# Eight cores, six transformer layers: the centring matrix loaded, the key zeroing split, the first loads reordered

## The edit

The centring matrix becomes an input and is the first load on ScalarE's queue. VectorE no longer makes it, and zeroes a quarter of the keys (`k2[:, 1, 0]`) beside its own half; POOL zeroes the other quarter. ScalarE zeroes one block of the values before its first squares instead of two, and four after them instead of three. On SyncE's queue K of the second head half now comes ahead of Q, then windows, the first attention's weights (`wT`) and the vectors, and then V; windows and vectors leave ScalarE's queue. The filler ahead of the first matmul is 5 x 128 columns instead of 3 x 256.

```diff
@@ -39,7 +39,7 @@
 COS_SIN = 2
 SPREADS = 2 * TWIN
 CROSSES = 2
-V2_POOL, V2_EARLY = 3, 2
+V2_POOL, V2_EARLY = 3, 1
 
 
 GUESS = float(0x5F3759DF)
@@ -86,7 +86,7 @@
     first = np.where((r < WINDOW) & (back < WINDOW), MASKED, window)
     windows = np.stack([first, window], 1)
     return {n: np.ascontiguousarray(a, dtype=f) for n, a in
-            {"windows": windows, "identity": np.eye(P)}.items()}
+            {"windows": windows, "identity": np.eye(P), "centring": np.eye(P) - 1.0 / DIM}.items()}
 
 
 def at_least(eng, sem, value):
@@ -96,7 +96,7 @@
 
 
 def layers_kernel(nc, x_d, wqkvT_d, vectors_d, rows_d, wqkv_d, rotary_d, wo_d, w1_d, w2_d,
-                  windows_d, identity_d, out_d):
+                  windows_d, identity_d, centring_d, out_d):
     with ExitStack() as ctx:
         def sb(name, shape, dt=F32):
             return ctx.enter_context(nc.sbuf_tensor(name, shape, dt))
@@ -204,7 +204,7 @@
         mean_set, zeroed, v2_zeroed, copied16 = sems(
             "mean_set zeroed v2_zeroed copied16")
         k2_zeroed, = pairs("k2_zeroed")
-        loaded_rotary, centring_ready, tables_warm = sems("loaded_k_rotary loaded_q_rotary"), sem("centring_ready"), sem("tables_warm")
+        loaded_rotary, loaded_centring, tables_warm = sems("loaded_k_rotary loaded_q_rotary"), sem("loaded_centring"), sem("tables_warm")
         tables_ready = pairs("cosines_ready low_sines_ready high_sines_ready")
 
         loaded_wo, loaded_w12 = sems("loaded_wo_even loaded_wo_odd"), sems("loaded_w12_even loaded_w12_odd")
@@ -335,14 +335,19 @@
                                  values.broadcast_to([WINDOW, n, HALF])).then_inc(done, 16)
 
             sp.dma_start(acc[:, :], x_d).then_inc(loaded_x, 16)
-            for h in range(2):
-                for i in (Q, K):
-                    sp.dma_start(wqkv[:, 0, h, i], wqkv_d[0, h][:, i]).then_inc(loaded_wqkv[0][i][h], 16)
-                    if h == 0:
-                        sp.dma_start(rotary[:, i, 0:ANGLES + DIM_HEAD], rotary_d[:, i, 0:ANGLES + DIM_HEAD]).then_inc(loaded_rotary[i], 16)
-            for h in range(2):
-                sp.dma_start(wqkv[:, 0, h, V], wqkv_d[0, h][:, V]).then_inc(loaded_wqkv[0][V][h], 16)
+            def load_first(h, i):
+                sp.dma_start(wqkv[:, 0, h, i], wqkv_d[0, h][:, i]).then_inc(loaded_wqkv[0][i][h], 16)
+
+            for i in (Q, K):
+                load_first(0, i)
+                sp.dma_start(rotary[:, i, 0:ANGLES + DIM_HEAD], rotary_d[:, i, 0:ANGLES + DIM_HEAD]).then_inc(loaded_rotary[i], 16)
+            load_first(1, K)
+            load_first(1, Q)
+            sp.dma_start(windows[:, :, :], windows_d).then_inc(loaded_windows, 16)
             sp.dma_start(wT[:, :, :], wqkvT_d).then_inc(loaded_first, 16)
+            sp.dma_start(vectors[:, :], vectors_d).then_inc(loaded_vectors, 16)
+            load_first(0, V)
+            load_first(1, V)
             sp.dma_start(rows0[:, :, :], rows_d).then_inc(loaded_rows, 16)
             for h in range(2):
                 load_wo(0, h)
@@ -468,7 +473,7 @@
 
 
             nc.gpsimd.memset(v2[:, 0:V2_POOL], 0.0).then_inc(v2_zeroed, 1)
-            nc.gpsimd.memset(k2[:, 1], 0.0).then_inc(k2_zeroed[1], 1)
+            nc.gpsimd.memset(k2[:, 1, 1], 0.0).then_inc(k2_zeroed[1], 1)
             pool.wait_ge(zeroed, 5)
             for t in range(TILES):
                 pool.wait_ge(veps0_ready, t + 1)
@@ -579,7 +584,7 @@
                     act.wait_ge(k_turned[h], u + 1)
 
                     wait_unit_before(act, scored[h], u)
-                    act.wait_ge(k2_zeroed[h], 1)
+                    act.wait_ge(k2_zeroed[h], 1 + h)
                     for par in range(2):
                         rows = slice(par * DIM_HEAD, (par + 1) * DIM_HEAD)
                         nc.scalar.activation(
@@ -634,6 +639,7 @@
                                          bias=b1[0:PART, layer(u), 1, f:f + 1]).then_inc(gate_ready, 1)
 
 
+            act.dma_start(centring[:, :], centring_d).then_inc(loaded_centring, 16)
             act.dma_start(ident[:, :], identity_d).then_inc(loaded_ident, 16)
             act.wait_ge(zeroed, 1)
             nc.scalar.activation(unused[:, 0:1], minus_half[:, 0:1], ACT.Exp).then_inc(tables_warm, 1)
@@ -648,8 +654,6 @@
             for t in range(TILES):
                 act.wait_ge(centred0, t + 1)
                 nc.scalar.activation(sq0[:, tokens(t)], first_bank[t][:, 0:P], ACT.Square).then_inc(sq0_ready, 1)
-            act.dma_start(windows[:, :, :], windows_d).then_inc(loaded_windows, 16)
-            act.dma_start(vectors[:, :], vectors_d).then_inc(loaded_vectors, 16)
             zero_values(range(V2_POOL + V2_EARLY, WINDOWS))
 
             def first_windows():
@@ -1039,8 +1043,7 @@
 
 
             nc.vector.memset(k2[:, 0], 0.0).then_inc(k2_zeroed[0], 1)
-            dve.wait_ge(loaded_ident, 16)
-            nc.vector.tensor_scalar(centring[:, :], ident[:, :], -1.0 / DIM, None, ALU.add).then_inc(centring_ready, 1)
+            nc.vector.memset(k2[:, 1, 0], 0.0).then_inc(k2_zeroed[1], 1)
             for t in range(TILES):
                 dve.wait_ge(sq0_ready, t + 1)
                 nc.vector.tensor_copy(xc0[:, tokens(t)], first_bank[t][:, 0:P]).then_inc(xc0_ready, 1)
@@ -1496,9 +1499,9 @@
                                      mean[:, 0:1].broadcast_to([P, columns]), start=True, stop=True)
 
             pe.wait_ge(mean_set, 1)
-            keep_busy(3, 2 * P)
+            keep_busy(5, P)
             pe.wait_ge(loaded_x, 16)
-            pe.wait_ge(centring_ready, 1)
+            pe.wait_ge(loaded_centring, 16)
             for t in range(TILES):
                 nc.tensor.matmul(first_bank[t][:, 0:P], centring[:, :], acc[:, tokens(t)],
                                  start=True, stop=True).then_inc(centred0, 1)
```

## The computation

```python
xn = _layernorm(x, axis=-1)                      # the start of everything
x = x + attn_ref(xn, Wq, bq, Wk, bk, Wv, bv) + ffn_ref(xn, ...)

def ffn_ref(x, ...):                             # DEPTH = 6, HEADS = 16, DIM_HEAD = 64
    for i in range(6):
        x = attn_layer(shift_tokens(x), Wqkv[i], q_scale[i], k_scale[i], Wo[i]) + x
        x = ffn_layer(shift_tokens(x), ln_g[i], ln_b[i], W1[i], b1[i], W2[i], b2[i]) + x
    return x

def attn_layer(x, ...):                          # window of 32 keys and the 32 before them
    q, k, v = split(x @ Wqkv)
    q, k = rotary(l2norm(q) * qs), rotary(l2norm(k) * ksc)
    return local_attention(q, k, v) @ Wo
```

## Baseline

| | us |
|---|---|
| time, median of 3 runs | 278.33 (278.15 to 278.49) |
| the profiled execution, time | 278.99 |
| its span, the slowest core | 276.8 |
| spans of the eight cores | 272.2 to 276.8 |
| PE busy over the page's span of 276.0 | 254.3 (92%) |
| DVE, ACT, POOL busy | 218.3, 194.0, 163.9 |

### Its profile

How to read it: one execution, slowest core, us unless ns; L and a number is a source line. 1 busy time by engine, 2 the same in 40 slices (tenths; PEclk the granted TensorE clock), 3 DMA queues, 4 the chain that set the end, 5 groups by cost and what they waited for, 6 DMA issues and landing times.

```text
span 276.0 us, 7570 instructions; the slowest of 8 cores (272.2 to 276.8 us)
## 1 busy us (share of the span) xinstructions
PE 254.3 (92%) x2622; PEld 173.1 (63%) x2622; DVE 218.3 (79%) x561; ACT 194.0 (70%) x354; POOL 163.9 (59%) x182
## 2 busy tenths in 40 slices
PE   6968799999999999999999999999999999899696
PEld 4644567576577576577577567567667657466474
DVE  5498887897897897897897897896897897885633
ACT  5667568769768768768768768768768758568541
POOL 7578747267467467468468368378377565547000
PEclk9999999999999999999999999999999999999999
DMA  6932562824732633734705725804725703301400
GB/s 148 280 130 50 121 179 69 188 74 95 169 81 64 163 107 84 182 81 113 193 28 120 144 84 124 191 16 106 173 69 129 200 3 82 74 0 42 99 11 10
DMA packets 17894, 29.49 MB, mean 107 GB/s; under 512 B 3008, under 2 KB 5184, under 8 KB 17856
## 3 DMA queue, kind: packets, MB, share of 16 engines
q1 hardware_dynamic: 17424, 28.85, 42.4%
q10 hardware_dynamic: 432, 0.16, 0.2%
HBM read 17.07 MB, written 0.13 MB: 62 GB/s over the span
## 4 chain that ended last, share of the span: by engine, by line
PE 42%; DVE 24%; issue 15%; ACT 12%; POOL 5%; DMA 1%; DVEq 1%; ACTq 0%; POOLq 0%
PE proj L1309 16%; PE turn L1295 9%; PE score L1356 5%; ACT sq L555 4%; DVE on L929 4%; ACT L625 3%; DVE rsin L879 3%; DVE rcos L870 2%; POOL qkr L438 2%; PE mix L1385 2%; DVE root_p L844 2%; DVE den L914 2%; PE stats L1429 2%; POOL rcos L431 2%; DVE root_h L846 1%
## 5 line engine op out<-in xcount | busy, mean ns | idle before, releaser
L1309 PE MATMUL proj<-wqkv,x_attn 128*128 128x512 f32 x144 | 77.8, 625 | 4.4 <-ACT sq L555 3.8
L431 POOL TENSOR_TENSOR rcos<-rcos,rsin 128x512 f32<-128x512 f32 x24 | 30.4, 1268 | 26.3 <-DVE rsin L879 22.6
L447 POOL TENSOR_TENSOR rsin<-q_raw,tables 128x512 f32<-128x512 f32 x24 | 30.5, 1270 | 22.5 <-ACT q_raw L562 22.5
L555 ACT ACTIVATE sq<-proj 128x512 f32<-128x512 f32 x48 | 28.6, 598 | 15.5 <-DVE rsin L879 6.5
L870 DVE TENSOR_TENSOR rcos<-proj,tables 128x512 f32<-128x512 f32 x48 | 32.8, 686 | 7.7 <-PE proj L1309 7.7
L454 POOL TENSOR_TENSOR rcos<-rcos,rsin 128x512 f32<-128x512 f32 x24 | 30.5, 1272 | 11.3 <-DVE root_h L840 9.7
L461 POOL TENSOR_TENSOR qkr<-rcos,rnorm 128x512 f32<-128x512 f32 x24 | 25.0, 1042 | 17.9 <-DVE rnorm L849 11.5
L585 ACT ACTIVATE k<-turn 64x512 f32<-64x512 f32 x48 | 28.3, 590 | 6.5 <-PE turn L1295 5.6
L1385 PEld LDWEIGHTS mix<-v,pT 128*32 128x32 f32 x768 | 19.8, 109 | 19.0 <-issue 11.2
L1295 PE MATMUL turn<-ident,qkr 128*128 128x128 f32 x192 | 30.0, 279 | 1.4 <-ACT k L585 0.5
L856 DVE TENSOR_REDUCE ssum<-sq 128x16 f32<-128x1024 f32 x24 | 29.2, 1218 | 2.6 <-issue 1.4
(11 more groups left out here) (116 smaller groups left out, 464.8 us busy)
## 6 DMA issues: line engine op xcount, KB each, us to landing
wqkv<-in_Wqkv_dram SPq DMA_DIRECT2D x36, 256.0 KB, 4.7
v<-vn SPq DMA_DIRECT2D x72, 128.0 KB, 2.4
wo<-in_Wo_dram SPq DMA_DIRECT2D x12, 256.0 KB, 5.3
v<-vn SPq DMA_DIRECT2D x36, 64.0 KB, 2.0
w<-in_W_dram SPq DMA_DIRECT2D x6, 342.0 KB, 5.5
w<-in_W_dram SPq DMA_DIRECT2D x6, 192.0 KB, 4.6
rotary<-in_rotary_dram SPq DMA_DIRECT2D x2, 160.0 KB, 7.3
rotary<-in_rotary_dram SPq DMA_DIRECT2D x2, 128.0 KB, 5.0
```

Source lines behind the costliest of these rows:

```text
L431: nc.gpsimd.tensor_tensor(rcos[:, h, K], rcos[:, h, K], rsin[:, h, K], ALU.add).then_inc(k_added[h], 1)
L447: nc.gpsimd.tensor_tensor(halves(rsin[:, h, Q]), halves(q_raw[:, h])[:, :, ::-1, :], rotary_table(u, Q, 1), ALU.mult).then_inc(q_rotated_s ...
L555: nc.scalar.activation(sq[:, h, i], proj_bank[i][:, :], ACT.Square).then_inc(squared[i][h], 1)
L1309: nc.tensor.matmul(proj_bank[h if i == V else i][:, :], x_attn[:, tokens(u)], wqkv[:, layer(u) % 2, h, i], start=True, stop=True).then_inc ...
```

## On the chip

The kernel now needs 0.59% less time.

| | before | after |
|---|---|---|
| time, median us | 278.33 (5 runs, 278.15 to 278.73) | 276.85 (5 runs; the undisturbed ones 276.52 to 277.2) |
| ratio to before | | 0.9941, 95% interval 0.9924 to 0.9958 |
| profiled execution, time | 278.99 | 276.56 |
| its span, slowest core | 276.8 (core 6) | 274.8 (core 7) |
| spans of the eight cores | 272.2 to 276.8 | 272.5 to 274.8 |

The comparison leaves out one of the five runs after (299.9 us, with one die at a granted clock of 0.82), and those of the experiments leave out two like it: one of 16 runs of the kernel before (298.6 us) and one of 7 of the kernel in which POOL waits (295.61 us). The medians differ by 1.48 us; by the ratio it is 1.6 us (1.2 to 2.1). The kernel is faster.

The account below looks back on a forecast made before the run. Bound by a serial start on each core: identity landing, VectorE making the centring matrix, first centring matmul. Taking VectorE's step off gives 278.3 - 2.0 = 276.3 us, additions staying off the chain; range 275.2 to 277.4.

Parts of the forecast that it names:

- The first matmul can start near 3.65 instead of 5.67: 2.0 us.: At each core's start: with the centring matrix loaded by about 3.6 us, the first centring matmul starts 2.0 us earlier.
- From there the work is only shifted.: From the first four projection passes (3.43 us, starting at 8.0 instead of 10.02), later work keeps its length: 276.3 us.
- If the shorter idle makes those passes quicker, up to 1.5 us more.: First four projection passes: TensorE's shorter idle may quicken them, for up to 1.5 us on top of the 2.0.
- The terms held to be off the path.: Start: VectorE's extra zeroing (0.88 us), POOL's zeroing, ScalarE's four blocks and later rotary loads all stay off the chain.
- The rotary loads: Start: landing 5.1 us after issue, some 0.3 us later with 64 KB more ahead; their tables have over 1 us slack.
- The strongest way to the other side: Second projection group at 0.86 us a pass, loads 0.8 us late: costs 2.8 us, 279.1 us; slower by over 0.2%: 0.05.

## Review

### Why the prediction was right, and where one of its terms was off

**What was forecast, and what came.** The forecast was 276.3 us, 2.0 us less than before, from one step taken off the start of every core: making the centring matrix on VectorE. Measured were 276.85 us, 1.48 us less, and by the ratio of runs 0.9941 (0.9924 to 0.9958) 1.6 us less, with 2.0 inside the interval. The direction held, and so did the step that was to go; the size was taken somewhat too large, and the step was not the same on every core.

**The main cause.** VectorE's operation that makes the 128x128 matrix takes 0.23 us alone. In the kernel before it took up to 1.92 us, because it could not run while POOL was zeroing the keys: on the five cores where the identity landed too late it ended at 5.53 us, 0.08 us after POOL's zeroing, and the first centring matmul stood at 5.67 us. On the three others the operation ended at 3.78 us and the matmul stood at 3.93. With the matrix loaded it stands at 3.65 to 4.10 us on all. Shown by three kernels: with the matrix still made on VectorE and POOL only held back until it was made, the time fell by a ratio of 0.9926 (0.9898 to 0.9954), to 277.13 us (the runs compared: 275.14 to 277.57); with the matrix loaded and nothing else changed 276.82 us, ratio 0.9936 (0.9919 to 0.9952); with POOL's zeroing halved and the matrix still made, the late cores had their matmul at 4.82 instead of 5.67 us, and the ratio was 0.9978 (0.9968 to 0.9989). The prediction named both, the 1.93 us operation and POOL's zeroing beside it, but did not say that the zeroing caused the length. It needed no more, since loading the matrix removes the operation and the wait with it.

**"The first matmul can start near 3.65 instead of 5.67: 2.0 us."** It started at 3.90 on the slowest core after, 1.77 us earlier. The 64 KB of the matrix landed 3.02 us after issue there where the identity had taken 2.85, and TensorE began 0.14 us behind it. Over the cores the start varies from 3.65 to 4.10. The term was too large by 0.23 us.

**"From there the work is only shifted."** This is the step that failed in detail. On the slowest cores of the two traces the lead was 1.77 us at the first projection and 1.43 us behind the four passes, which took 3.61 us on the chain instead of 3.26: by the lengths of the rows TensorE's clock rose between 12.5 and 13.3 us from the start in both, and so later in the work. The prediction had left these passes at the length they had before. On the chain of the slowest core before:

```profile
10.20 3.26 PE proj L1309 x4
13.46 0.02 issue
```

and after:

```profile
8.43 3.61 PE proj L1312 x4
12.03 0.02 issue
```

Then 0.57 us came back at the first mix. It waits for the moved values, and SyncE issued those ten moves in 7.32 us instead of 7.95. On the slowest core before:

```profile
25.26 7.95 SPq L334 DMA_DIRECT2D v<-vn  x10
```

and after:

```profile
23.82 7.32 SPq L334 DMA_DIRECT2D v<-vn  x10
```

The mix begins 0.2 to 0.3 us after the end of each, at 33.44 and 31.44. TensorE's timeline on the slowest core before:

```profile
33.44 1.08 PE L1385 MATMUL mix<-v,pT 128*32 128x128 f32 x32 [1.36 <-issue]
```

and after:

```profile
31.44 1.08 PE L1388 MATMUL mix<-v,pT 128*32 128x128 f32 x32 [0.81 <-ACT pT L610]
```

That is 2.00 us of lead between these two cores, as forecast, but by luck: a loss and a gain that the forecast had not named cancel; ten such issues took 7.1 to 8.0 us on the cores of both kernels, so this part is spread and no gain of the change. Over all runs 1.5 to 1.6 us stay.

**"If the shorter idle makes those passes quicker, up to 1.5 us more."** It happened on some cores, and it was worth nothing here: the passes took 2.0 us on two cores before and on four after, and as the metric is the slowest core, a rise that misses half of the cores moves nothing. Whether the idle is the reason stays open. What was tested is the short idle that is left after the change (0.26 to 0.71 us between the filler and the first centring matmul): with the old, longer filler put back, which leaves hardly any, the passes took 2.0 us on three of eight cores, and the ratio to before was the same, 0.9943. The long idle before (1.85 us on five cores) was not tested by itself; in the six traces (both kernels and the four experiments) no core whose first centring matmul came at 4.81 us or later had passes of 2.0 us, and 20 of the 39 others had.

**The terms held to be off the path.** They were off it: with the load alone the time was the same as with the whole change, and but for the landing of the matrix itself, at its head, no wait for a load or a zeroing stands on the chain after. The rotary loads, held to come some 0.3 us later than before, came 0.2 us sooner (4.9 us after issue instead of 5.1). The strongest way to the other side, projections of the second group at 0.86 us a pass and late loads, did not come: that group's four passes took 1.96 us both before and after.

**What would have sharpened it.** Only the slowest core was read, and the forecast took the same step off each core. Three of the eight had the matmul at 3.93 us already (the operation took 0.35 to 0.52 us there) and had nothing like 2 us to gain, and the passes took 2.0 us on two and up to 3.8 on others. The whole spread between cores, 4.6 us before and 2.3 after, arises before the first mix.

### What to carry to other kernels

Where a VectorE operation of SBUF data that should take 0.2 us takes 2, look at what POOL does beside it, and whether both end together; ordering the two (one wait) was worth as much here as removing the operation. Read such a start on all cores: a landing 0.2 us later cost 1.7 us, and in a metric of the slowest core the unlucky ones count. A saving at the start came through to the end almost whole, because all cores ran the same 243 us from the first mix on.

### What the runs showed of the hardware

- A VectorE `tensor_scalar` of 128x128 float32, SBUF to SBUF, took 0.23 us while POOL was idle and 1.92 us beside a POOL `memset` of 2,048 columns that began 0.03 us after it by the trace. With POOL's `memset` cut to 1,024 columns (0.95 us) it ended at 4.67 instead of 5.53 us, each time 0.08 us after POOL's.
- Between two POOL operations in a row VectorE's waiting one got in: it ended 0.08 us after the first, and the second was drawn out, from 1.80 to 1.88 us.
- Cores of one execution with the same instructions saw TensorE's clock rise for good anywhere from before 3.93 us (with POOL waiting, core 3, whose first centring pair took 0.46 us) to about 13 us; on four passes this was 1.98 against 3.78 us. In the six traces two to six of the eight cores had the early rise.
- The granted clock of the profile read 1.00 from 2 to 20 us on 25 of the 28 cores whose four passes took over 2.5 us, where passes at the upper level take 0.43 us each and 2.0 us in all. For the first microseconds the lengths of the matmuls are the better witness.
